# Normalised rows stored as three phase planes instead of interleaved rows

**Profile.** The page is one execution under the profiler, slowest core; times in us unless marked ns, Lnnn a source line. Parts: engine busy times, 40 slices in busy tenths (PEclk is TensorE's granted clock), DMA queues, the critical chain, the costliest instruction groups (busy, mean ns, idle before and its releaser), DMA issues.

```text
span 2212.7 us, 30679 instructions
## 1 busy us (share of the span) xinstructions
PE 2047.4 (93%) x10070; PEld 1704.7 (77%) x10070; DVE 1972.9 (89%) x3860; ACT 1324.6 (60%) x2316; POOL 553.2 (25%) x341
## 2 busy tenths in 40 slices
PE   1888899999998999999998999999999999999998
PEld 0777777787776777777777777778777777778887
DVE  6877889999997999999998899999999999998997
ACT  5668876456767676446667766546766544443343
POOL 0121222222222222222222222222222222222222
PEclk7999999999999999999999999999999999999999
DMA  9745644444555555335545655433564342332321
GB/s 349 257 154 185 219 157 132 160 149 141 180 197 184 190 197 182 123 112 200 179 162 195 212 178 170 149 106 129 178 217 156 112 156 90 112 112 86 116 90 68
DMA packets 218557, 356.46 MB, mean 161 GB/s; under 512 B 5280, under 2 KB 201888, under 8 KB 218400
## 3 DMA queue, kind: packets, MB, share of 16 engines
q1 hardware_dynamic: 218400, 354.51, 46.6%
HBM read 236.52 MB, written 117.96 MB: 160 GB/s over the span
## 4 chain that ended last, share of the span: by engine, by line
PE 56%; DVE 24%; ACT 9%; issue 7%; DMA 2%; DVEq 1%; POOL 0%; ACTq 0%; SPq 0%; POOLq 0%
PE y_ps L361 29%; PE one_ps L361 14%; PE minus_ps L361 13%; DVE z L689 10%; ACT positive L493 5%; DMA stat_in<-in_x 2%; DVE ends L716 2%; DVE e L699 2%; ACT xn L467 2%; DVE part L668 1%; DVE z L701 1%; DVE y_ps L677 1%; DVE e L713 1%; DVE y_ps L671 1%; DVE y_ps L673 1%
## 5 line engine op out<-in xcount | busy, mean ns | idle before, releaser
L351 POOL TENSOR_TENSOR xr<-positive,xr 128x800 f32<-128x800 f32 (+1 forms) x334 | 551.8, 1652 | 1653.3 <-DVE middle L705 1241.9
L361 PE MATMUL y_ps<-ends,w 128*128 128x264 f32 (+1 forms) x4008 | 813.7, 358 | 19.2 <-DVE y_ps L673 11.7
L361 PEld LDWEIGHTS y_ps<-ends,w 128*128 128x128 f32 x4008 | 680.3, 190 | 131.4 <-issue 14.8
L361 PE MATMUL y_ps<-e,w 128*128 128x272 f32 (+1 forms) x2004 | 466.9, 369 | 90.6 <-ACT positive L493 87.5
L361 PEld LDWEIGHTS y_ps<-e,w 128*128 128x128 f32 x2004 | 336.7, 190 | 195.4 <-DVE e L699 115.2
L491 ACT ACTIVATE positive<-y_ps 128x272 f32<-128x272 f32 (+1 forms) x334 | 164.3, 492 | 528.4 <-DVE z L689 511.6
L689 DVE SCALAR_TENSOR_TENSOR z<-y_ps,xn 128x864 f32<-128x864 f32 (+1 forms) x326 | 378.9, 1162 | 87.3 <-PE y_ps L361 72.9
L361 PE MATMUL one_ps<-middle,w 128*128 128x272 f32 (+1 forms) x2004 | 453.6, 362 | 0.0
L361 PE MATMUL minus_ps<-middle,w 128*128 128x272 f32 (+1 forms) x2004 | 452.2, 361 | 0.0
L467 ACT ACTIVATE xn<-xr,norm 128x300 f32<-128x300 f32 x764 | 428.8, 623 | 1.4 <-DVE norm L655 1.4
L361 PEld LDWEIGHTS one_ps<-middle,w 128*128 128x128 f32 x2004 | 347.2, 190 | 58.7 <-DVE middle L705 0.5
(11 more groups left out here) (59 smaller groups left out, 692.0 us busy)
## 6 DMA issues: line engine op xcount, KB each, us to landing
stat_in<-in_x SPq DMA_DIRECT2D x128, 900.0 KB, 7.2
xr<-in_x SPq DMA_DIRECT2D x96, 1200.0 KB, 8.6
out<-xr SPq DMA_DIRECT2D x96, 1200.0 KB, 5.9
xr<-in_taps SPq DMA_DIRECT2D x1, 576.0 KB, 10.2
bias_col<-in_bias SPq DMA_DIRECT2D x1, 0.5 KB, 11.2
```

The source lines that it names most:

```text
L351: nc.gpsimd.tensor_tensor(x_row(c, n, lo, hi), positive[lane][:, lo:hi, :], x_row(c, n, lo, hi), ALU.add).then_inc(row_final[lane], 1)
L361: return nc.tensor.matmul(bank, weight, moving, start=start, stop=stop, skip_group_check=True)
```

**Timings so far.**

| what | value |
|---|---|
| median of 3 runs | 2214.79 us (2211.91 to 2215.43) |
| profiled execution, its own time | 2214.41 us |
| profiled execution, span | 2212.7 us |
| PE busy | 2047.4 us, 93% |
| DVE busy | 1972.9 us, 89% |
| ACT busy | 1324.6 us, 60% |
| POOL busy | 553.2 us, 25% |
| chain that ended last | PE 56%, DVE 24%, ACT 9%, issue 7%, DMA 2% |
| of it `z` by VectorE, L689 | 10% |
| of it `xn` by ScalarE, L467 | 2% |
| granted TensorE clock | 0.986 |

**Task.**

```python
x: (64, 128, 36, 100) f32          # images, channels, rows, width
def step(carry, x_row):            # x_row: one row of the group-normalised x
    inp = x_row + carry
    out = relu(conv_row(inp) + bias[None, :, None])   # 9 taps along the width, 128 -> 128 channels
    return (out, out)
x_rows = jnp.transpose(_gn(x), (2, 0, 1, 3))
_, outs = jax.lax.scan(step, zeros, x_rows)
return x + jnp.transpose(outs, (1, 2, 0, 3))
```

**Patch.**

`xn` held each image as 36 groups of three consecutive columns (108 elements a row, width 100 filled), and ScalarE wrote one image with one operation of 300 contiguous-row elements; VectorE read it with a stride of three elements, as phase planes. Now `xn` holds the three planes apart, and ScalarE writes an image with two operations: phase 0 (3 rows x 34 elements) and phases 1 and 2 (3 rows x 2 planes x 33 elements), which read the raw rows with a stride of three elements and write contiguous runs. VectorE's reads of `xn` in L685 and L689 become contiguous runs. The four images that VectorE normalises at the start are written in the same way. The number of elements is unchanged.

```diff
-        xn = per_chain(lambda n: sb(n, [C, NS, R, G * ROW]), "xn")
+        xn = per_chain(lambda n: sb(n, [C, NS, R, M, S]), "xn")
...
         def xn_row(c, n, lo, hi):
             k, r = divmod(n, R)
-            return xn[c][:, k % NS, r, ROW * lo:ROW * hi].rearrange("p (s m) -> p m s", m=M)
+            return xn[c][:, k % NS, r, :, K * lo:K * hi]
...
-        def image_rows(c, k, b):
-            return (xr[c][:, k % XS, b, :].rearrange("p (r w) -> p r w", w=W),
-                    xn[c][:, k % NS, :, ROW * b:ROW * b + W])
+        def image_planes(c, k, b):
+            rows = xr[c][:, k % XS, b, :].rearrange("p (r w) -> p r w", w=W)
+            at = K * b
+            return ((rows[:, :, 0:W:M], xn[c][:, k % NS, :, 0, at:at + U]),
+                    (rows[:, :, 1:W].rearrange("p r (k m) -> p r m k", m=M)[:, :, 0:2, :],
+                     xn[c][:, k % NS, :, 1:M, at:at + U - 1]))
...
                 for b in range(first, end):
-                    rows, rows_n = image_rows(c, k, b)
-                    last = nc.scalar.activation(rows_n, rows, ACT.Identity,
-                                                scale=norm[c][:, g % 2, 0, b:b + 1],
-                                                bias=norm[c][:, g % 2, 1, b:b + 1])
+                    for rows, rows_n in image_planes(c, k, b):
+                        last = nc.scalar.activation(rows_n, rows, ACT.Identity,
+                                                    scale=norm[c][:, g % 2, 0, b:b + 1],
+                                                    bias=norm[c][:, g % 2, 1, b:b + 1])
```

More of the change, by code:

```diff
@@ L31, in conv_scan_kernel @@
     PLANE = S + 2
-    ROW = M * K
     R = 3
@@ L583, in _ @@
             for c in CHAINS:
-                last = clear(xn[c][:, :, :, :])
+                last = clear(xn[c][:, :, :, :, :])
             last.then_inc(pads_cleared, 1)
@@ L762, in _ @@
             for b in range(HELP, G):
-                rows, rows_n = image_rows(0, 0, b)
-                last = nc.vector.tensor_scalar(rows_n, rows, norm[0][:, 0, 0, b:b + 1], norm[0][:, 0, 1, b:b + 1],
-                                               ALU.mult, ALU.add)
+                for rows, rows_n in image_planes(0, 0, b):
+                    last = nc.vector.tensor_scalar(rows_n, rows, norm[0][:, 0, 0, b:b + 1],
+                                                   norm[0][:, 0, 1, b:b + 1], ALU.mult, ALU.add)
             last.then_inc(first_normalised, 1)
```

**Estimate beforehand.** The prediction took TensorE as busy nearly throughout, waiting once per full step on ScalarE's read of `y_ps` behind lane 0's `z`. Terms -33 - 6 + 8 = -31 us gave 2184 us, range 2168 to 2216.

**Outcome.** Change in run time: +1.5%.

The changed kernel takes 2246.49 us (median of 4 runs, 2245.77 to 2250.14) against 2214.51 us before in the same comparison: the ratio is 1.0146, 95% interval 1.0133 to 1.0158. It became 1.5% slower, where 1.4% faster was forecast. The profiled execution has a span of 2248.4 us (before: 2212.7 us).

The account below looks back on a forecast made before the run.

Parts of the forecast that it names:

- The gain: VectorE's `z`: contiguous planes instead of stride three bring the full form from 1328 to about 1060 ns, half to about 610.
- 33 us were counted for 121: Full steps: lane 0's shorter `z` moves ScalarE's read and TensorE forward, 121 x 0.27 us, within 60.5 us of waits.
- the charge for ScalarE's longer normalisation: ScalarE's two strided-read operations cost 0.25 to 0.4 us more per image, 0.75 to 1.2 us for three.
- hidden: Full steps: ScalarE's idle 1.73 us before lane 0's read and 0.73 us before lane 1's absorb nearly all extra time.
- 8 us in the first steps: First 23 steps: ScalarE also takes the statistics and has less room, so 8 us of loss was charged.
- -6 for the last ones: The 23 steps at the end, with two half `z` operations each: 6 us of gain.
- The other side: `z` keeps 1328 ns and ScalarE's longer operations delay reads in the first and some later steps: 2228 us; slower 0.10.

**Why the prediction was wrong.**

**The gain was right in kind and size.** The claim was that the stride of three in `xn` slowed VectorE's `z` operation, and that contiguous planes would bring it from 1328 to about 1060 ns. It came to 1057 ns (606 for the half form, 742 before), and it stayed at 1331 ns in a kernel that kept the old layout and only split ScalarE's operation. TensorE's wait of 0.32 us in a full step vanished and the step fell from 14.15 to 13.89 us. In the 114 full steps (both lanes with eight images each) in which the statistics of the two chains do not meet this made 22.0 us, where 33 us were counted for 121: every third step gave only 0.12 us (14.15 to 14.03 us), and the six steps in which they meet gave nothing. The Trainium skill, "SBUF — State Buffer", section "Door 1: The DMA port swizzle", says that consecutive accesses to the same 16-byte line run at full bandwidth and each one that crosses to a new line pays, and that fp32 strides up to 4 elements are free. A stride of three was not free here: 1.36 ns an element before, (1057 - 606) / 432 = 1.04 ns after.

**The step that failed is the charge for ScalarE's longer normalisation, and this is the main cause.** The prediction put it at 0.25 to 0.4 us more per image and said that nearly all would be hidden, leaving 8 us in the first steps. The price per image was only a little low: three images in a row took 2.99 us instead of 1.68, or 0.44 us more each. What failed is "hidden". The sum was -33 us for the full steps, -6 for the last ones and +8 for the first, -31 in all; the traces have -22.0, +10.4 and +25.2 us, with +19.7 for the steps in which the statistics of both chains meet and +2.3 before the first step, which were not in the sum, 35.7 us in all (32.0 between the medians).

That it is the second operation per image was tested from both sides. With one strided operation per image (column 99 left out) the kernel took 2194.2 us, 20 us faster than before and 52 us faster than the changed one; with two contiguous operations per image and the old layout it took 2247.77 us, 33 us slower than before. So the strided read costs 0.16 us an image and is affordable, and the second operation costs 0.28 us and, together with it, turns the gain into a loss.

**It was not hidden, for want of a deadline.** The prediction set the longer normalisation against ScalarE's idle time in one full step. There it was hidden, but for 0.14 us in every third step. It did not ask what waits behind each piece in the other kinds of step. There are three such places (the two lanes are the two streams of rows that take turns; a piece is two or three images that ScalarE normalises in a row):

- In the last 22 steps three images stand between ScalarE's reads of the two lanes, and the second read, which TensorE waits for, came 1.07 us late. The prediction had 6 us of gain at the end; it was a loss of 10.4 us. With the pieces placed ahead of the first read the stretch fell from 188.30 to 174.64 us, below the 177.87 us before the change; the kernel stayed at 2244.92 us, since the first steps lost by it.
- Where the statistics of both chains meet (6 steps), VectorE's `z` of lane 1 already waited 3.62 us for the last two images before the change. That wait grew to 4.47 us, and the stretch lost 19.7 us.
- In the first 24 steps the loss was 25.2 us, where 8 were charged. It grew with ScalarE's time per image, 0.56 us before: +4.3 us with one strided operation (0.72 us), +13.4 us with two contiguous ones (0.84 us), +25.2 us with two strided ones (1.00 us).

The waits in these first 24 steps, kernel before and then the changed one (total us, times, longest):

```profile
PE y_ps L361 <- ACT positive L493: 24.1, 23, 3.3
...
DVE z L689 <- ACT xn L467: 4.8, 7, 0.9
```

```profile
PE y_ps L363 <- ACT positive L495: 44.2, 35, 4.6
...
DVE z L691 <- ACT xn L469: 12.7, 8, 2.0
```

TensorE's waits for ScalarE's read grew by 20.1 us, which is most of the 25.2, and its busy time there, for the same work, by 7.6 us (197.92 to 205.53); the granted clock was at half for 41.0 us of it instead of 23.9. Cutting ScalarE's statistics to a quarter in both kernels left 18.9 us of the loss, and moving the pieces ahead of the first read made this stretch 10.3 us longer. So the loss is not put right by lighter statistics or by this other place of the pieces alone; how the two share it in the first steps stays open.

**The clock was not in the sum at all.** Where the statistics of both chains meet, TensorE's stand (its wait for ScalarE's read of `y_ps`) grew from 2.77 to 3.39 us; before, the matmuls behind it ran at a granted clock of 2.4 GHz (six in 1.61 us), after, at 1.2 GHz (3.06 us), in all six steps. With the gap filled by repeated products the clock stayed up and the kernel took 2232.58 us instead of 2246.49, although it did more work. Of the 19.7 us, 14.7 are therefore the clock and 5.0 ScalarE's length. From the first step to the end of the run the time at half clock grew from 25.9 to 78.6 us: 41.0 of it in the first 24 steps (23.9 before) and 34.1 in the six steps (none before). The Trainium skill, "TensorE: Matmul & The Clock Gate", Part 1, says that throttled is the default and that activity releases the throttle; the filled gap agrees, in that the clock stayed at 2.4 GHz where TensorE had work (six matmuls in 1.61 us).

**The other side was half seen.** The strongest way to a slower kernel was said to be that `z` keeps its 1328 ns and that ScalarE's longer operations delay the reads in the first steps and in some later ones, for 2228 us. The first half did not happen and the second did, and it was enough alone. The kernel with the old layout and two contiguous operations is close to that case (`z` at 1331 ns, 0.28 us more per image, which lies within the estimate), and it took 2247.77 us: what the delays cost was underrated there too.

**What to carry to other kernels.**

When work moves from the engine that bounds the steps to one with idle time, set its new length against the nearest thing that waits behind each of its pieces, in every kind of step (ends, full steps, steps with extra work), not against the mean idle time. Splitting an operation to get a better layout costs a second fixed part that can exceed the price of the strided access; one strided operation is worth trying first (here it would still need a way to write column 99). A stand of TensorE that is already a few microseconds long is the place to look at: a little more can also cost the clock behind it, and its length alone does not tell whether it will.

**What the runs showed of the hardware that was not expected.**

- ScalarE, 300 fp32 elements back to back: 0.56 us in one contiguous operation, 0.72 us in one read with a stride of three (297 elements), 0.84 us in two contiguous ones, 1.00 us in two strided ones. The two costs add: 0.16 and 0.28 us on top of 0.56.
- The length of TensorE's stand alone did not decide what the clock did behind it. Where the statistics of both chains meet, it stayed at full after 2.77 and 2.79 us in the kernel before and fell to half after 3.06 to 3.39 us in the changed one, in all six steps. But with one strided operation it fell after 2.84 us; with two contiguous ones it fell after 3.33 and after 2.64 us and stayed at full after 3.34 us; and in the first steps of the kernel before it stayed at full after 3.30 us. The same six matmuls, kernel with two contiguous operations:

```profile
693.08 3.04 PE L362 MATMUL y_ps<-e,w 128*128 128x272 f32 x6 [3.33 <-ACT positive L494]
...
1217.17 1.61 PE L362 MATMUL y_ps<-e,w 128*128 128x272 f32 x6 [3.34 <-ACT positive L494]
...
1253.15 3.06 PE L362 MATMUL y_ps<-e,w 128*128 128x272 f32 x6 [2.64 <-ACT positive L494]
```

- 2.75 us of repeated products in such a stand of the changed kernel kept the clock at full, and made it 13.9 us faster.
- VectorE's plain copy of 864 elements did not gain from the contiguous planes as `z` did:

```profile
L687 DVE COPY z<-xn 128x864 f32<-128x864 f32 x7 | 7.4, 1050 | 6.0 <-ACT xn L469 6.0
```

It took 948 ns with the strided read before. The copy of 432 elements did gain, from 543 to 456 ns.
